# The opening norm of the next batch is moved into the last FFN of the current one, in a kernel of four interleaved streams

## The chip, the cores and the metric

The kernel runs on one core of a Trainium2 chip. The metric is device time in microseconds (us), the median of several executions. The engines are named TensorE (PE; PEld is its weight load), VectorE (DVE), ScalarE (ACT), GpSimd (POOL) and SyncE (SP, which here issues the DMAs).

## The reference

Sixteen batches of 256 tokens of width 128 go through one attention block and two layers, each of local attention and an FFN. All is float32.

```
x -> layer_norm -> q (8 heads of 64), one shared k and v -> l2norm(q), l2norm(k)
  -> softmax(16 q k^T) v -> Wout -> layer_norm -> x1 = x + that          (attention block)
t = layer_norm(x1)
two layers:  t += local_attention(shift(t))    (window 64, looks back one window, rotary)
             t += FFN(layer_norm(shift(t)))    (w1: 128 -> 2*341, a * gelu(g), w2)
out = x1 + layer_norm(t)
```

Only the first operation matters for the change: the layer norm of x depends on the input alone, and on nothing of the batch before.

## The kernel before, in words

Four streams each work through four batches (rounds k = 0 to 3), 16 in all. A stream has its own buffers, its own two banks of PSUM (`BK[:, 0]` and `BK[:, 1]`) and its own semaphores. On each engine every stream is a generator that is cut by `yield` into steps: 304 steps for a stream on TensorE, 308 on ScalarE, 280 on VectorE, 112 on GpSimd, 15 on SyncE, with a few more for the preparation of weights. In what order the steps of the four streams stand in an engine's instruction queue is written out by hand, one digit for each turn, in the strings `TURNS`: 1216 digits for TensorE, 1233 for ScalarE, 1124 for VectorE, 448 for GpSimd, 60 for SyncE. Each engine executes its queue strictly in that order, so a step that waits holds up the steps of other streams behind it.

The chain of one stream from batch to batch, with the lines of the profile: the last FFN's w2 product (TensorE, L1064) is added to the residual `h` (VectorE, L780). Then `last_norm` takes statistics of `h` (`stats`, L576 to L580), a variance (L585), a power on GpSimd (`norm_rstd`, L341), the normalization into `y` (L589), and the sum into `x1` (L791), which SyncE stores (L315). After it VectorE's `attention_block` of the next batch takes the statistics of `xin`, a second power follows on GpSimd, the normalization goes into the same `y`, TensorE transposes it (L821 through `transposes`), ScalarE copies it to `xT` (L401), and TensorE projects k and v (L870), then q (L872, L875). The input `xin` of the next batch is loaded by SyncE (L300) as soon as the current batch has written `x1` for the first time, in its attention block.

In the FFN (`layer_ffn`) TensorE shifts one half of `h` by a token (L1035), VectorE takes statistics of the shifted row and normalizes it, TensorE transposes it, ScalarE copies it (L512), TensorE computes three chunks of the hidden layer (L1051), ScalarE applies Gelu to each (L518), VectorE multiplies (L774), and TensorE multiplies by w2 (L1064). ScalarE needs a table load (L518, L485, L429) where it goes from Exp to Gelu or back.

Of the kernel before, what the change touches and what calls it, by code (L numbers as in the profile page):

```python
# [13 lines left out]
P = 128  # L14
TOK = 256
TILES = TOK // P
DIM = 128
# [18 lines left out]
OWN_LINKS = 45 + 2 * DEPTH  # L36
# [34 lines left out]
def sandwich_kernel(nc: bass.Bass, x, norm_g, Wq, Wkv, Wout, out_norm_g, wqkv, q_scale, k_scale, wo,  # L71
# [4 lines left out]
    with ExitStack() as ctx:  # L76
# [35 lines left out]
        st = per_stream(lambda s: sb(f"st{s}", [P, TILES, 2, 6]))  # L112
        aside = per_stream(lambda s: sb(f"aside{s}", [P, 1]))
# [73 lines left out]
        own = Signal("dve_own", OWN_LINKS)  # L187
        x1_ready = Signal("x1_written", 2)
        var_ready = Signal("variance_ready", 4 + DEPTH)
        rstd_ready = Signal("rstd_ready", 4 + DEPTH)  # L190
# [44 lines left out]
        def score_at(l, t, e):  # L235
            return HEADS + 2 * (l * TILES + t) + e

# [86 lines left out]
        def _(pool):  # L324
# [12 lines left out]
            def parts(s, k):  # L337
                def norm_rstd(n):

                    pool.wait_ge(var_ready[s], var_ready.at(k, n))  # L340
                    pool.tensor_tensor(rstd[s][:, :], arg[s][:, :], halfpow[:, 0:TILES],  # L341
                                       ALU.pow).then_inc(rstd_ready[s], 1)

                def attention_block():
                    yield
                    norm_rstd(0)
# [31 lines left out]
                def layer_ffn(l):  # L378
                    yield
                    norm_rstd(3 + l)  # L380

# [9 lines left out]
        def _(act):  # L391
# [3 lines left out]
            def parts(s, k):  # L395
                BK = ps[s]

                def attention_block():
                    yield
                    act.wait_ge(xT_ps[s], xT_ps.at(k, 0))  # L400
                    act.activation(xT[s][:, 1:TOK + 1], BK[:, 0, 0:TOK], copy).then_inc(xT_sb[s], 1)  # L401

                    yield
# [105 lines left out]
                def layer_ffn(l):  # L509
# [16 lines left out]
        def _(dve):  # L526
            dve.wait_ge(s_init, PRESETS)

# [34 lines left out]
            def parts(s, k):  # L563
                BK = ps[s]
                links = [0]

                def link(*instructions):

                    for ins in instructions:
                        ins.then_inc(own[s], 1)  # L570
                        links[0] += 1
                    dve.wait_ge(own[s], own.at(k, links[0] - 1))

                def stats(pieces):
# [13 lines left out]
                def normed(dst, src, t):  # L588
                    return dve.scalar_tensor_tensor(out=dst, in0=src, scalar=mv[s][:, t, 0:1],  # L589
                                                    in1=rstd[s][:, t:t + 1].broadcast_to(list(src.shape)),  # L590
                                                    op0=ALU.subtract, op1=ALU.mult)

                def attention_block():
# [4 lines left out]
                    yield  # L598
                    dve.wait_ge(s_ld[s], k * 16 + 16)
                    stats(lambda t: [xin[s][:, t, :]])  # L600
                    variance(1.0 + EPS, EPS * EPS)
                    yield
                    dve.wait_ge(rstd_ready[s], rstd_ready.at(k, 0))
                    for t in range(TILES):
                        ins = normed(y[s][:, t, :], xin[s][:, t, :], t)
                    ins.then_inc(y_ready[s], 1)
# [51 lines left out]
                    dve.wait_ge(rstd_ready[s], rstd_ready.at(k, 1))  # L658
# [8 lines left out]
                    dve.wait_ge(rstd_ready[s], rstd_ready.at(k, 2))  # L667
# [4 lines left out]
                def layer_attention(l):  # L672
# [14 lines left out]
                    def squared_norms(t, part):  # L687
# [3 lines left out]
                        if part == 0:  # L691
                            sums.then_inc(own[s], 1)
                            links[0] += 1
# [56 lines left out]
                def layer_ffn(l):  # L750
# [16 lines left out]
                    ins.then_inc(y_ready[s], 1)  # L767

# [13 lines left out]
                def last_norm():  # L782
# [5 lines left out]
                    dve.wait_ge(rstd_ready[s], rstd_ready.at(k, 3 + DEPTH))  # L788
# [4 lines left out]
                    assert links[0] == OWN_LINKS, links[0]  # L793
# [6 lines left out]
        def _(pe):  # L800
# [14 lines left out]
            def parts(s, k):  # L815
# [42 lines left out]

                def attention_block():
                    yield  # L860
                    pe.wait_ge(y_ready[s], y_ready.at(k, 0))
                    for t in range(TILES):
                        ins = transposes(BK[:, 0, cols(t)], y[s][:, t, :])
                    ins.then_inc(xT_ps[s], 1)
# [162 lines left out]
                def layer_ffn(l):  # L1027
# [38 lines left out]
                    ins.then_inc(out_ps[s], 1)  # L1066

# [5 lines left out]
def nothing():  # L1073
# [6 lines left out]
        "200133120213011213020323102013221300213301230120213321032013"  # L1080
    ),
    "gpsimd": (
        "0321001122331001000100111001212100303122220233231132233221200000033131311103202120022231331011322223"
        "1030300231331112322233030131001101001010012211022022223113023323122333033002303011101132212202012001"
        "3113332230123201130003233113223232303011000000111111002200222132131122033322313232000300323300013110"
        "1022211222310313112333233122303000211311223322033001010000111202000122112220112212133223333331200330"
        "011013301103102122120121022333303212320333323123"
    ),
    "scalar": (
        "0001012110232200313131121200121020312022330130031100321311031023022332233020013101003210010001011100"  # L1090
        "0111100200202000020212123322311122233201130231330203222212211321232323030110211002021020013133333133"
        "3013200012213310031300002132130011302010213302121112212201302312112122200233223122332301003101333333"
        "2302331031121032001110011030211222003312122311001210103123322320203331021323001232302010010203010131"
# [90 lines left out]
```

## Time and profile before

| | |
|---|---|
| median of 3 runs | 1022.24 us (1022.1 to 1024.68) |
| the profiled execution | 1026.69 us, its span 1024.9 us |
| mean granted TensorE clock | 0.985 |
| TensorE busy | 948.1 us (93%), weight loads 671.1 us (65%) |
| VectorE / ScalarE / GpSimd busy | 766.8 / 765.4 / 620.3 us |
| HBM traffic | 6.56 MB read, 2.10 MB written |

The span runs from the first to the last instruction. Busy time is the time covered by at least one instruction of an engine; matmuls overlap one another, so their durations sum to more than the time that they cover.

### The profile page before, as it was taken

The page shows a single profiled execution, that of the slowest core. Times are in us where ns is not written, and L with a number is a line of the kernel's source. Part 1 is how long each engine was busy: PE and PEld are TensorE (multiplying, and loading weights), DVE is VectorE, ACT ScalarE, POOL GpSimd, SP SyncE. Part 2 cuts the span into 40 slices and gives each one's busy share as a digit, 9 for nine tenths or more (in the row PEclk, how much of TensorE's full clock was granted, in tenths as well). Part 3 has the DMA queues.
Part 4 walks back from the last instruction along what each step waited for, and adds up shares of the span by engine and source line. Part 5 has one row for each costly group of instructions (what it writes and reads, how often), then busy time and mean ns, then how long its engine had stood idle before and what let it go on. Part 6 is the DMA issues. An engine that isn't in the chain of part 4 may idle for free.

```text
span 1024.9 us, 24661 instructions
## 1 busy us (share of the span) xinstructions
PE 948.1 (93%) x9496; PEld 671.1 (65%) x9496; DVE 766.8 (75%) x2268; ACT 765.4 (75%) x2163; POOL 620.3 (61%) x479
## 2 busy tenths in 40 slices
PE   5997889999998999999999999999899989998996
PEld 3664667667765666667776566777687656676775
DVE  5259967886758978887756989888756797797665
ACT  3745686899765778888797587888976568978883
POOL 5218775885523875778433668769732387758752
PEclk9999899999999999999999999999899999999999
DMA  6000110000000000000000011000000001000100
GB/s 195 2 2 1 32 32 2 12 22 17 7 2 12 23 17 19 9 23 12 22 1 7 1 32 28 12 12 22 12 12 6 1 12 27 3 11 2 32 12 21
DMA packets 16374, 18.63 MB, mean 18 GB/s; under 512 B 4437, under 2 KB 11393, under 8 KB 16257
## 3 DMA queue, kind: packets, MB, share of 16 engines
q1 hardware_dynamic: 16257, 17.06, 6.3%
q8 instruction: 75, 1.23, 0.5%
q14 instruction: 42, 0.34, 0.1%
HBM read 6.56 MB, written 2.10 MB: 8 GB/s over the span
## 4 chain that ended last, share of the span: by engine, by line
PE 65%; ACT 18%; DVE 13%; issue 2%; POOL 1%; DMA 0%; SPq 0%; POOLq 0%; DVEq 0%; ACTq 0%
PE ps L919 12%; PE ps L854 7%; PE ps L821 7%; ACT ta L485 7%; PE ps L842 6%; PE ps L1051 6%; PE ps L897 5%; PE ps L995 4%; PE ps L952 3%; PE ps L1064 3%; PE ps L1021 3%; PE ps L1011 2%; DVE nmax L710 2%; DVE ta L681 2%; DVE tb L684 2%
## 5 line engine op out<-in xcount | busy, mean ns | idle before, releaser
L341 POOL TENSOR_TENSOR rstd<-arg,halfpow 128x2 f32<-128x2 f32 x96 | 70.0, 731 | 233.1 <-DVE arg L585 170.2
L919 PE MATMUL ps<-wqkv_s,xT 128*128 128x512 f32 x384 | 201.2, 623 | 10.7 <-ACT xT L453 7.2
L485 ACT ACTIVATE ta<-ps,nmax 128x128 f32<-128x128 f32 x512 | 182.6, 388 | 26.2 <-DVE nmax L710 25.6
L363 POOL TENSOR_TENSOR ta<-ta,tb 128x512 f32<-128x512 f32 x128 | 165.8, 1307 | 55.5 <-DVE tb L684 55.1
L367 POOL TENSOR_TENSOR rn<-sm,halfpow 128x16 f32<-128x16 f32 x64 | 190.5, 2980 | 3.4 <-DVE sm L696 2.5
L374 POOL TENSOR_TENSOR ta<-ta,rsm 128x512 f32<-128x512 f32 x128 | 139.7, 1101 | 59.2 <-DVE rsm L715 58.9
L485 ACT ACTIVATION_READ_ACCUMULATOR ta<-ps,nmax 128x1 f32 x512 | 116.5, 228 | 0.0
L681 DVE TENSOR_TENSOR ta<-ps,tab 128x512 f32<-128x512 f32 x128 | 87.8, 686 | 30.0 <-ACT tc L462 29.6
L821 PE MATMUL ps<-ident,ta 128*128 128x128 f32 x672 | 98.8, 278 | 9.9 <-DVE ta L703 7.1
L710 DVE TENSOR_REDUCE nmax<-ps 128x4 f32<-128x512 f32 x128 | 84.2, 682 | 26.5 <-PE ps L952 25.9
L1051 PE MATMUL ps<-xT,w_s 128*128 128x256 f32 (+1 forms) x384 | 100.2, 390 | 2.9 <-ACT xT L512 2.7
L821 PEld LDWEIGHTS ps<-ident,ta 128*128 128x128 f32 x672 | 77.5, 142 | 36.8 <-DVE ta L703 15.5
L462 ACT ACTIVATE tc<-ps 128x512 f32<-128x512 f32 x128 | 76.3, 610 | 28.8 <-PE ps L919 16.1
L703 DVE TENSOR_TENSOR ta<-ta,rn 128x512 f32<-128x512 f32 x128 | 94.9, 762 | 0.8 <-POOL rn L367 0.5
L919 PEld LDWEIGHTS ps<-wqkv_s,xT 128*128 128x128 f32 x384 | 62.9, 195 | 45.4 <-issue 18.7
L429 ACT ACTIVATE ta<-ps 128x512 f32<-128x512 f32 x128 | 69.3, 606 | 30.5 <-PE ps L897 30.1
L350 POOL TENSOR_TENSOR rn<-sm,halfpow 128x9 f32<-128x9 f32 x32 | 57.4, 1802 | 49.6 <-DVE sm L614 49.2
L684 DVE TENSOR_TENSOR tb<-ps,tab 128x512 f32<-128x512 f32 x128 | 87.1, 680 | 0.0
L995 PE MATMUL ps<-ident,ta 128*128 128x128 f32 x512 | 78.2, 282 | 7.6 <-ACT ta L485 6.0
L689 DVE TENSOR_REDUCE ss<-tc 128x8 f32<-128x512 f32 x128 | 83.1, 673 | 0.0
L1051 PEld LDWEIGHTS ps<-xT,w_s 128*128 128x128 f32 (+1 forms) x384 | 64.1, 180 | 25.7 <-issue 7.9
L995 PEld LDWEIGHTS ps<-ident,ta 128*128 128x128 f32 x512 | 59.4, 144 | 31.5 <-ACT ta L485 13.6
(113 smaller groups left out, 1975.8 us busy)
## 6 DMA issues: line engine op xcount, KB each, us to landing
tb<-tb SPq DMA_DIRECT2D x64, 128.0 KB, 2.3
xin<-in_L_attn_x_dram SPq DMA_DIRECT2D x16, 128.0 KB, 2.2
out_dram<-x SPq DMA_DIRECT2D x16, 128.0 KB, 1.7
wqkv_s<-in_L_ffn_wqkv_dram SPq DMA_DIRECT2D x2, 768.0 KB, 7.4
w_raw<-in_L_ffn_w_dram SPq DMA_DIRECT2D x1, 682.0 KB
wo_s<-in_L_ffn_wo_dram SPq DMA_DIRECT2D x1, 512.0 KB, 9.8
wq_s<-in_L_attn_Wq_dram SPq DMA_DIRECT2D x1, 256.0 KB, 3.0
wout_s<-in_L_attn_Wout_dram SPq DMA_DIRECT2D x4, 64.0 KB
```

The source lines that it names most:

```text
L363: pool.tensor_tensor(t1[s][:, t, this], t1[s][:, t, this], t2[s][:, t, this], ALU.add).then_inc(qk_rot[s], 1)
L367: pool.tensor_tensor(rn[s][:, t, :], sm[s][:, t, :], halfpow[:, 0:2 * HEADS], ALU.pow).then_inc(rn_ready[s], 1)
L374: pool.tensor_tensor(probs, probs, rsm[s][:, t, e, :].unsqueeze(2).broadcast_to([P, PAIRS, P]), ALU.mult).then_inc(pn_ready[s], 1)
L485: ins = act.activation(pb[s][:, t, e, c, :], BK[:, e, cols(c)], ACT.Exp, bias=nmax[s][:, t, e, c:c + 1], accum_out=psm[s][:, t, e, c:c + 1])
L681: dve.tensor_tensor(t1[s][:, t, this].rearrange("p (h d) -> p h d", d=DH), heads, cs, ALU.mult)
L684: dve.tensor_tensor(t2[s][:, t, this].rearrange("p (h b d) -> p h b d", b=2, d=DH // 2), turned, sn, ALU.mult).then_inc(qk_t[s], 1)
L703: dve.tensor_tensor(by_head(qk[s][:, t, this]), by_head(t1[s][:, t, this]), rn[s][:, t, part * HEADS:(part + 1) * HEADS].unsqueeze(2).broa ...
L710: dve.tensor_reduce(nmax[s][:, t, e, :], BK[:, e, :].rearrange("p (c n) -> p c n", c=PAIRS), AX_X, ALU.max, negate=True).then_inc(mx_ready ...
L821: ins = pe.transpose(dst[:, cols(c)], src[:, cols(c)], ident[:, :])
L919: return pe.matmul(BK[:, bank, :], shifted(t), wqkv_s[l][:, part * INNER:(part + 1) * INNER], start=True, stop=True)
L995: ins = pe.transpose(BK[:, bank, cols(c)], pb[s][:, t, e, c, :], ident[:, :])
L1051: ins = pe.matmul(BK[0:n, c % 2, part * TOK:(part + 1) * TOK], w1_s[l][:, part * HID + c0:part * HID + c0 + n], xT[s][:, 1:TOK + 1], start ...
```

## The change

The norm and the turning (transposes and copy) of the next batch's x are taken out of `attention_block` for all rounds but the first and are put into `layer_ffn` of the last layer. They have buffers of their own: `z` in place of `y`, and `zst`, `zmv`, `zarg`, `zrstd` in place of `st`, `mv`, `arg`, `rstd`. On VectorE the statistics stand between the FFN's variance and its normalization, the normalization right after the FFN's; on GpSimd the power follows that of the FFN; on ScalarE the copy follows the last Gelu; on TensorE the transposes follow the w2 matmuls. The first kv projection of a batch now also waits for the residual of the batch before, since it writes the PSUM half from which that residual is read. The semaphore counts of the norms are renumbered (`norm_at`), and all five strings of `TURNS` are new, of the same lengths. The numbers and kinds of instructions are the same.

```diff
+        z = per_stream(lambda s: sb(f"z{s}", [P, TILES, DIM]))
+        zst = per_stream(lambda s: sb(f"zst{s}", [P, TILES, 2, 6]))
+        zmv = per_stream(lambda s: sb(f"zmv{s}", [P, TILES, 2]))
+        zarg = per_stream(lambda s: sb(f"zarg{s}", [P, TILES]))
+        zrstd = per_stream(lambda s: sb(f"zrstd{s}", [P, TILES]))
...
+        def norm_at(k, n):
+
+            if n == 0:
+                return NORMS * k if k else 1
+            return NORMS * k + 1 + n + (n == NORMS - 1 and k + 1 < ROUNDS)
...
 (GpSimd)
                 def layer_ffn(l):
                     yield
                     norm_rstd(3 + l)
+                    if l == DEPTH - 1 and k + 1 < ROUNDS:
+                        yield from opening(k + 1)
...
 (ScalarE)
+                def opening(q):
+                    yield
+                    act.wait_ge(xT_ps[s], xT_ps.at(q, 0))
+                    act.activation(xT[s][:, 1:TOK + 1], BK[:, 0, 0:TOK], copy).then_inc(xT_sb[s], 1)
...
                         act.activation(gate[s][0:n, c, :], BK[0:n, c % 2, TOK:2 * TOK], ACT.Gelu,
                                        bias=b1f[0:n, l, 1, c:c + 1]).then_inc(gate_sb[s], 1)
+                    if l == DEPTH - 1 and k + 1 < ROUNDS:
+                        yield from opening(k + 1)
...
 (VectorE)
+                def opening_stats(q):
+                    dve.wait_ge(s_ld[s], q * 16 + 16)
+                    stats(lambda t: [xin[s][:, t, :]], zst, zmv)
+                    dve.tensor_scalar(zarg[s][:, :], zmv[s][:, :, 1], 1.0 + EPS, EPS * EPS,
+                                      ALU.mult, ALU.add).then_inc(var_ready[s], 1)
+
+                def opening_normed(q):
+                    dve.wait_ge(rstd_ready[s], norm_at(q, 0))
+                    for t in range(TILES):
+                        ins = normed(z[s][:, t, :], xin[s][:, t, :], t, zmv, zrstd)
+                    ins.then_inc(y_ready[s], 1)
...
                     stats(lambda t: [h[s][:, t, 0:64], late[t]])
                     variance()
-                    yield
-                    dve.wait_ge(rstd_ready[s], rstd_ready.at(k, 3 + l))
+                    if l == DEPTH - 1 and k + 1 < ROUNDS:
+                        yield
+                        opening_stats(k + 1)
+                    yield
+                    dve.wait_ge(rstd_ready[s], norm_at(k, 3 + l))
                     for t in range(TILES):
                         normed(y[s][:, t, 0:64], h[s][:, t, 0:64], t)
                         ins = normed(y[s][:, t, 64:128], late[t], t)
                     ins.then_inc(y_ready[s], 1)
+                    if l == DEPTH - 1 and k + 1 < ROUNDS:
+                        yield
+                        opening_normed(k + 1)
...
 (TensorE)
+                def opening(q):
+                    yield
+                    pe.wait_ge(y_ready[s], y_ready.at(q, 0))
+                    for t in range(TILES):
+                        ins = transposes(BK[:, 0, cols(t)], z[s][:, t, :])
+                    ins.then_inc(xT_ps[s], 1)
...
                     pe.wait_ge(xT_sb[s], xT_sb.at(k, 0))
                     if k == 0:
                         pe.wait_ge(s_wd, FIRST_SCALED)
+                    else:
+                        pe.wait_ge(h_ready[s], h_ready.at(k - 1, 2 * DEPTH))
...
                     ins.then_inc(out_ps[s], 1)
+                    if l == DEPTH - 1 and k + 1 < ROUNDS:
+                        yield from opening(k + 1)
...
 (the first of the thirteen lines of TensorE's order)
-        "0020111023020311312102213021021033201301031013120310231100232323010011020130021002031211113000322020"
+        "0021012102003013101320103202101012101020100332130120103020320311002002111200312022311313001121232002"
```

## Rows read from the trace of the kernel before

**Rows 1.** The page: span, busy time of the engines, granted clock in 40 slices.

```profile
span 1024.9 us, 24661 instructions
PE 948.1 (93%) x9496; PEld 671.1 (65%) x9496; DVE 766.8 (75%) x2268; ACT 765.4 (75%) x2163; POOL 620.3 (61%) x479
PEclk9999899999999999999999999999899999999999
```

**Rows 2.** Busy time by window: start, middle, tail.

```profile
core 0: us, PE busy (x) PEld busy (x) DVE busy (x) ACT busy (x) POOL busy (x), PEclk, DMA share, GB/s
0.00:12.00 12.00, 1.33 (x5) 0.96 (x6) 5.68 (x32) 1.67 (x2) 6.16 (x35) 1.00 0.49 135
12.00:1012.50 1000.50, 940.59 (x9455) 665.00 (x9454) 753.89 (x2209) 761.94 (x2157) 612.76 (x442) 0.99 0.06 16
1012.50:1025.00 12.50, 6.20 (x38) 5.12 (x38) 7.19 (x28) 1.80 (x4) 1.39 (x2) 0.82 0.12 42
```

**Rows 3.** The page: shares of the engines in the chain that ended last.

```profile
PE 65%; ACT 18%; DVE 13%; issue 2%; POOL 1%; DMA 0%; SPq 0%; POOLq 0%; DVEq 0%; ACTq 0%
```

**Rows 4.** Timeline of one passage (start us, us, instructions), other streams' left out.

```profile
243.54 0.42 DVE L780 TENSOR_TENSOR h<-h,ps 128x256 f32<-128x256 f32 x1 [0.98 <-PE ps L1064]
...
244.91 0.48 DVE L576 BATCH_NORM_STATS2 st<-h 128x6 f32<-128x128 f32 x2
...
245.96 0.71 POOL L341 TENSOR_TENSOR rstd<-arg,halfpow 128x2 f32<-128x2 f32 x1 [0.17 <-DVE arg L585]
...
247.21 0.61 DVE L589 SCALAR_TENSOR_TENSOR y<-h,mv,rstd 128x128 f32<-128x128 f32 x2
...
248.46 0.41 DVE L791 TENSOR_TENSOR x<-x,y 128x256 f32<-128x256 f32 x1
...
248.79 0.48 DVE L576 BATCH_NORM_STATS2 st<-xin 128x6 f32<-128x128 f32 x2
...
249.84 0.70 POOL L341 TENSOR_TENSOR rstd<-arg,halfpow 128x2 f32<-128x2 f32 x1 [0.31 <-DVE arg L585]
...
250.57 0.61 DVE L589 SCALAR_TENSOR_TENSOR y<-xin,mv,rstd 128x128 f32<-128x128 f32 x2 [0.81 <-POOL rstd L341]
...
251.57 0.38 PE L821 MATMUL ps<-ident,y 128*128 128x128 f32 x2
...
251.99 0.39 ACT L401 ACTIVATE xT<-ps 128x256 f32<-128x256 f32 x1
...
252.68 0.61 PE L870 MATMUL ps<-wkv_s,xT 128*128 128x128 f32 x4
```

**Rows 5.** Windows over the ten stretches that hold the twelve passages, columns as before.

```profile
496.50:511.10 14.60, 12.56 (x174) 9.66 (x172) 11.48 (x46) 10.02 (x31) 5.12 (x7) 1.00 0.14 38
...
743.50:750.90 7.40, 7.37 (x70) 6.60 (x69) 3.50 (x18) 5.10 (x12) 3.52 (x4) 0.96 0.06 20
...
779.50:794.50 15.00, 15.00 (x166) 10.10 (x165) 8.94 (x42) 10.98 (x25) 2.86 (x5) 1.00 0.03 10
sum 95.50, PE 90.68 PEld 64.76 DVE 63.81 ACT 66.96 POOL 33.14; mean PE 9.07 PEld 6.48 DVE 6.38 ACT 6.70 POOL 3.31
```

**Rows 6.** Groups: busy us, mean ns of one, idle before.

```profile
L919 PE MATMUL ps<-wqkv_s,xT 128*128 128x512 f32 x384 | 201.2, 623 | 10.7 <-ACT xT L453 7.2 <-DVE tb L684 3.1
...
L518 ACT ACT_TABLE_LOAD x32 | 41.1, 1283 | 0.6
...
L485 ACT ACT_TABLE_LOAD x23 | 29.5, 1283 | 0.4
```

**Rows 7.** Waits of TensorE: us in total, times, longest.

```profile
PE ps L821 <- DVE y L589: 16.2, 10, 8.8
PE ps L919 <- ACT xT L453: 7.2, 8, 1.4
...
PE ps L1051 <- ACT xT L512: 2.7, 4, 1.2
```

**Rows 8.** The loads of later batches on SyncE's queue, duration ns.

```profile
L300 SPq DMA_DIRECT2D xin<-in_L_attn_x_dram x12: 333/394/592, 105.4 to 630.6; - x12
...
DMA to landing us min/median/max: 1.9/2.1/2.6
```

More of the change, by code:

```diff
@@ L35 @@
 PRESETS = 3 + 6 * STREAMS
-OWN_LINKS = 45 + 2 * DEPTH
+NORMS = 4 + DEPTH
 def shape_constants():
@@ L185, in at @@
                 return k * self.per + (n + 1)
-        own = Signal("dve_own", OWN_LINKS)
+        own = [sem(f"dve_own{s}") for s in range(STREAMS)]
         x1_ready = Signal("x1_written", 2)
-        var_ready = Signal("variance_ready", 4 + DEPTH)
-        rstd_ready = Signal("rstd_ready", 4 + DEPTH)
+        var_ready = Signal("variance_ready", NORMS)
+        rstd_ready = Signal("rstd_ready", NORMS)
         y_ready = Signal("normed_ready", 1 + DEPTH)
@@ L338, in norm_rstd @@
                 def norm_rstd(n):
-                    pool.wait_ge(var_ready[s], var_ready.at(k, n))
+                    pool.wait_ge(var_ready[s], norm_at(k, n))
                     pool.tensor_tensor(rstd[s][:, :], arg[s][:, :], halfpow[:, 0:TILES],
                                        ALU.pow).then_inc(rstd_ready[s], 1)
+                def opening(q):
+                    yield
+                    pool.wait_ge(var_ready[s], norm_at(q, 0))
+                    pool.tensor_tensor(zrstd[s][:, :], zarg[s][:, :], halfpow[:, 0:TILES],
+                                       ALU.pow).then_inc(rstd_ready[s], 1)
                 def attention_block():
-                    yield
-                    norm_rstd(0)
+                    if k == 0:
+                        yield from opening(0)
                     for t in range(TILES):
@@ L396, in parts @@
                 BK = ps[s]
+                def opening(q):
+                    yield
+                    act.wait_ge(xT_ps[s], xT_ps.at(q, 0))
+                    act.activation(xT[s][:, 1:TOK + 1], BK[:, 0, 0:TOK], copy).then_inc(xT_sb[s], 1)
                 def attention_block():
-                    yield
-                    act.wait_ge(xT_ps[s], xT_ps.at(k, 0))
-                    act.activation(xT[s][:, 1:TOK + 1], BK[:, 0, 0:TOK], copy).then_inc(xT_sb[s], 1)
+                    if k == 0:
+                        yield from opening(0)
                     yield
@@ L527, in _ @@
             dve.wait_ge(s_init, PRESETS)
+            links = [0] * STREAMS
             def scale_first_projections():
@@ L564, in parts @@
                 BK = ps[s]
-                links = [0]
                 def link(*instructions):
@@ L570, in link, with stats @@
                         ins.then_inc(own[s], 1)
-                        links[0] += 1
-                    dve.wait_ge(own[s], own.at(k, links[0] - 1))
-                def stats(pieces):
+                        links[s] += 1
+                    dve.wait_ge(own[s], links[s])
+                def stats(pieces, st=st, mv=mv):
                     link(*[dve.bn_stats(st[s][:, t, a, :], piece)
@@ L586, in variance, with normed @@
                                       ALU.mult, ALU.add).then_inc(var_ready[s], 1)
-                def normed(dst, src, t):
+                def normed(dst, src, t, mv=mv, rstd=rstd):
                     return dve.scalar_tensor_tensor(out=dst, in0=src, scalar=mv[s][:, t, 0:1],
@@ L597, in attention_block @@
                         scale_first_projections()
[L598 to L606, printed above, removed]
+                    if k == 0:
+                        yield
+                        opening_stats(0)
+                        yield
+                        opening_normed(0)
                     for t in range(TILES):
@@ L857, in four_heads, with opening @@
                     ins.then_inc(ao_ps[s], 1)
-                def attention_block():
[L860 to L864, printed above, removed]
+                def opening(q):
+                    yield
+                    pe.wait_ge(y_ready[s], y_ready.at(q, 0))
+                    for t in range(TILES):
+                        ins = transposes(BK[:, 0, cols(t)], z[s][:, t, :])
+                    ins.then_inc(xT_ps[s], 1)
+                def attention_block():
+                    if k == 0:
+                        yield from opening(0)
                     yield
@@ L1132 @@
+        "2211030023012012301223010220103301033012233103012331210213010202011003323232001011232102103101223010"
+        "3103132031231210332201100110122131332213231030310223302310002021222302301232003213113301031321202102"
+        "0123322310021012321331002200302233022323030113122021313113021030123303110012202331211322313233131123"
+        "2332322232333333"
     ),
```

92 lines of the change are left out of this document (44 added, 48 removed).

## The prediction

> **What bounds the kernel now.** I read the page first: the busy shares say that TensorE (PE) works 948.1 of 1024.9 us, VectorE and ScalarE three quarters of the span, GpSimd 61% [rows 1]. So TensorE is the engine to watch, and no change here takes a single instruction from it. The second view, the window table, says where its 77 us of idle time lie: 10.7 of the first 12 us and 6.3 of the last 12.5 us are start and tail, and 59.9 us are spread over the 1000.5 us between [rows 2]. No order of the middle can win more than these 59.9 us of plain idle time. But "busy" is softer than it looks: the 384 projection matmuls of 512 columns last 623 ns each, 239 us if laid end to end, and cover 201.2 us [rows 6], because each overlaps its neighbour wherever the next one could start in time. A step that has to wait for another engine drains the array first, and that drain is booked as busy. Third, the chain of waits back from the last instruction: 65% TensorE, and some 33% on ScalarE, VectorE and GpSimd together [rows 3]. The kernel is thus mostly bound by TensorE's throughput and, for about a third of the chain, by latency between engines.
>
> [...]
>
> **The change part by part.** *What is moved.* In each of 4 streams, between two batches, the old order on one stream is: residual of the last FFN (L780), statistics and variance of the last norm, GpSimd's power, the normalization, the sum into x1, and only then the statistics of the next x, another power, another normalization, two transposes, ScalarE's copy, and the kv projection. The first such passage can be followed in the timeline [rows 4]: L780 ends at 243.96, the kv projection begins at 252.68: 8.7 us. Of these some 5.8 us are work: statistics to variance 0.97 (244.91 to 245.88), power 0.71, normalization 0.61, sum 0.41; again 0.97 (248.79 to 249.76), 0.70, 0.61, transposes 0.38, copy 0.39. The rest is time in which the step stands in a queue behind other streams. There are 3 passages in each of 4 streams. The ten stretches that hold all twelve sum to 95.5 us; two of them (14.6 and 15.0 us) hold two overlapping passages, so the eight single ones average (95.5 - 29.6)/8 = 8.2 us [rows 5].
>
> After the change the kv projection needs, after L780, only the semaphore of that residual (it frees the PSUM half that the FFN wrote), about 0.3 us, the time that rows 4 show from the copy's end (252.38) to the projection's start (252.68). So up to 7.9 us leave each passage, 24 us of each stream's 1020. The last norm, its sum and the store stay, now beside the next batch's projections; their next consumer is the x1 of the next batch, which is written at the far end of its attention block, so they are covered.
>
> *What is added ahead.* The same instructions now stand in the last FFN. On VectorE the opening statistics (0.97 us) lie between the FFN's variance and its normalization, where the stream waits 0.7 us for GpSimd's power anyway, so at most 0.3 us is new on the path. The opening's normalization (0.61 us) stands after the FFN's and before the first product with the gate; that product must first wait for transposes, copy, w1 matmuls and a Gelu, so it is covered. GpSimd gets its 0.7 us power earlier; it is 61% busy. TensorE's transposes (0.38) and ScalarE's copy (0.39) follow the FFN's last matmuls and do not hold them back: they run while VectorE forms the residual. For VectorE's in-order queue each of the inserted steps delays other streams by the same amount as before, only at another time. The x loads are issued on SyncE's queue long before: the last one starts at 630.6 us, lands in 2.1 us [rows 8], and the first passage after it begins at 743.5 us [rows 5]; opening it a few us sooner meets no DMA. The wait for it therefore holds up nobody behind it on VectorE. New buffers (z, zst, zmv, zarg, zrstd) cost no time. I charge 0.5 us per passage for what is added (bounds: 0, all covered; 1.6, both VectorE steps on the path), leaving about 7.4.
>
> *The new orders.* All five orders of turns are rewritten. Whether they use the freedom can be counted. In TensorE's order, between the FFN's last matmuls and the next kv projection of the same stream stood on average 10.7 turns of other streams (8.4 up to the transposes, 2.3 from there); in the new one 3.7 (1.3 and 2.4). One turn is worth 1024.9/1216 = 0.84 us, so 7 turns are 5.9 us for each passage, and 18 us for a stream. ScalarE's orders alternate between Exp and Gelu equally often (32 runs of each), so the 1.28 us table loads stay as many; 55 of them stand in two groups [rows 6]. Against the orders: the turns between the shift matmul and the transposes of the normed FFN input grow from 6.7 to 9.1 in the first FFN and from 5.3 to 7.8 in the second, so part of what the passage gives back is laid out as slack elsewhere.
>
> *From a stream's saving to the span.* What TensorE does in the passages now decides. In the ten stretches it is busy 90.68 of 95.50 us, idle only 5.0% [rows 5], less than the 6.0% of the whole middle (59.9 of 1000.5). The other streams cover most of the passage already. The saved latency is worth something only where the chain is not on TensorE, which is 35% of it: 0.35 x 3 x 7.4 = 7.8 us from the latency view, 0.35 x 3 x (5.9 - 0.5) = 5.7 us from the turns. I take 7 us. The profiled execution took 1026.69 us (span 1024.9 and 1.8 around it), 4.4 above the median of 1022.24, so the sum reads 1026.7 - 7 = 1019.7 for a profiled execution and 1022.2 - 7 = 1015 for a median.
>
> **The rivals.** *Hidden anyway* (1022, from 1019.2 to 1025.3). TensorE is 95% busy in the passages, so the stream that comes earlier only stands in its queue. For it: the idle share above. Against it: drains are booked as busy, and 33% of the chain is on other engines.
>
> *The whole latency comes out* (998 to 1005). If TensorE has real room, as the 239 against 201 us hint, the slowest stream sets the end and all of 3 x 7.9 = 24 us leave: 1022 - 24 = 998. Against it: TensorE is plainly occupied through the middle, and the four streams share it. [...]
>
> *Slower: the new TensorE order packs a stream's own steps together* (1026 to 1035). Its place is TensorE's in-order queue. I count 205 turns in the old order that follow directly on a turn of the same stream and 221 in the new. Where such a pair depends on a copy by ScalarE or a product by VectorE, TensorE waits at the head of its queue with all other streams behind it: such waits cost 7.2/8 = 0.9 and 2.7/4 = 0.7 us each in the trace, and those for a normed y 16.2 us in ten, the longest of them 8.8 [rows 7]. Sixteen more at 0.8 us are 12.8 us; not all pairs depend, and the gain of 7 would be set against it. At 9 such waits the gain of 7 us is used up, from 13 on the kernel is slower by 3 us or more; with all 16 waiting and no gain left it is 1022 + 12.8 = 1035. For it: a rewritten order need not hold on the chip. Against it: many such pairs are two projections or two halves of one sum and wait for nothing.
>
> **How the numbers follow.** Chances: my forecast (1007 to 1019) 0.45; the whole latency 0.10; hidden 0.22; slower 0.23. About 0.3%, 3 us, is what a measurement of this kernel can tell from no change, so faster is 0.55, same 0.22, slower 0.23. The predicted time is 1015. The range must leave out no more than 2 in 10: from 1001, which cuts off most of the full-latency case, to 1029, which takes in the milder half of the slower one. The forecast's own range is 1007 to 1019.
>
> **What would show it.** Right: the kv projection (L870 before) starts within about 1 to 3 us of the end of the second FFN's residual in all twelve passages, the opening transposes lie ahead of that residual's end, TensorE's idle time in the middle falls from 60 to near 53 us or its busy time falls by a few us with the same 9496 matmuls, and table loads remain as many. Wrong in one way: passages short, idle and span unchanged. Wrong in another: new waits of TensorE on copies and normed values, above all around the FFN's transposes, worth more than 7 us.

## The result, and the profile after

The changed kernel takes 1015.61 us (median of 4 runs, 1015.16 to 1015.93), the kernel before 1022.17 us in the same comparison (4 runs, 1021.8 to 1024.68). The ratio is 0.993, with a 95% interval from 0.9917 to 0.9942: faster by 0.7%. The profiled execution took 1015.93 us. Its page answers to [rows 1] and, in the line that begins with PE 57%, to [rows 3]:

```profile
span 1014.1 us, 24677 instructions
...
PE 943.4 (93%) x9496; PEld 662.7 (65%) x9496; DVE 772.4 (76%) x2268; ACT 766.8 (76%) x2163; POOL 617.2 (61%) x479
...
PEclk9999999999999999999999999999999999999999
...
PE 57%; ACT 26%; DVE 13%; issue 2%; POOL 0%; DMA 0%; SPq 0%; POOLq 0%; ACTq 0%; DVEq 0%
```

The matmuls are as many as before. The span is 10.8 us shorter, 4.7 us of it TensorE's busy time and 6.1 us its idle time. The granted clock rose from 0.985 to 0.995: no slice at 8 is left. Not all of the 10.8 us is the new schedule. TensorE's clock stood at its lower level (1.2 of 2.4 GHz) for 33.5 us of the span before and for 11.4 us after. A matmul of 512 columns takes 592 ns (median) at the full clock and 1059 to 1061 ns at the lower one, and outside these stretches their mean is 614 ns before and 612 after. The old orders show the same at another clock: in the kernel of the third experiment below (old code, old orders, the opening's work left out) the span was 1021.8 us at a clock of 0.991, and its page has

```profile
PE 943.8 (92%) x9496; PEld 667.7 (65%) x9496; DVE 752.1 (74%) x2244; ACT 765.4 (75%) x2163; POOL 613.2 (60%) x479
```

TensorE is thus busy there as long as in the changed kernel, but idle for 78.0 us; before it was 76.8, and in the changed kernel it is 70.7. So the fall of the busy time goes with the clock, and that of the idle time, 6.1 us, with the change. The profiled execution of before was also 4.4 us above its median. By window, answering to [rows 2]:

```profile
core 0: us, PE busy (x) PEld busy (x) DVE busy (x) ACT busy (x) POOL busy (x), PEclk, DMA share, GB/s
0.00:12.00 12.00, 1.17 (x4) 0.81 (x5) 5.01 (x31) 1.67 (x2) 5.34 (x34) 1.00 0.49 134
12.00:1000.00 988.00, 935.63 (x9456) 656.83 (x9454) 758.54 (x2205) 762.87 (x2156) 609.73 (x442) 1.00 0.06 17
1000.00:1014.10 14.10, 6.59 (x39) 5.04 (x38) 8.89 (x36) 2.28 (x5) 2.09 (x3) 0.91 0.11 37
```

Idle time in the middle is 988.0 - 935.63 = 52.4 us, against 59.9. Next comes the first passage of stream 0 in the timeline, the one of [rows 4], other streams left out (L818 is the residual L780, L858 the transposes L821, L421 the copy L401, L913 the kv projection L870, L829 the sum L791):

```profile
240.30 0.60 DVE L613 SCALAR_TENSOR_TENSOR z<-xin,zmv,zrstd 128x128 f32<-128x128 f32 x2
...
246.89 0.39 PE L858 MATMUL ps<-ident,z 128*128 128x128 f32 x2
247.10 0.42 DVE L818 TENSOR_TENSOR h<-h,ps 128x256 f32<-128x256 f32 x1 [0.22 <-PE ps L1107]
248.01 0.40 ACT L421 ACTIVATE xT<-ps 128x256 f32<-128x256 f32 x1
248.68 0.61 PE L913 MATMUL ps<-wkv_s,xT 128*128 128x128 f32 x4
249.32 0.28 ACT L430 ACTIVATE tc<-ps 128x128 f32<-128x128 f32 x1 [0.22 <-PE ps L913]
...
249.60 0.61 DVE L613 SCALAR_TENSOR_TENSOR y<-h,mv,rstd 128x128 f32<-128x128 f32 x2 [0.81 <-POOL rstd L353]
...
250.76 1.07 DVE L829 TENSOR_TENSOR x<-x,y 128x256 f32<-128x256 f32 x1
```

The normed x is ready 6 us before its transposes, which start before the residual; the projection begins 1.2 us after the residual's end (before: 8.7), the last norm goes on beside it, and ScalarE reads the projection's result at once. In ten of the twelve passages the opening's transposes start ahead of the residual's end, as here; in the two others they start 0.4 and 1.9 us behind it. The windows from each residual's end to the kv projection are now twelve, one for each passage (compare [rows 5]):

```profile
247.50:248.70 1.20, 1.19 (x12) 1.00 (x11) 1.12 (x8) 1.20 (x8) 0.00 (x0) 1.00 0.00 0
...
751.30:755.20 3.90, 3.90 (x46) 2.86 (x44) 3.52 (x14) 2.51 (x6) 2.12 (x2) 1.00 0.10 34
...
sum 20.20, PE 20.15 PEld 15.28 DVE 15.70 ACT 15.04 POOL 5.42; mean PE 1.68 PEld 1.27 DVE 1.31 ACT 1.25 POOL 0.45
```

A passage takes 1.7 us on the mean (0.3 to 3.9). Counted singly in the same way, the twelve of before took 9.3 us (7 to 13). Last, TensorE's waits, answering to [rows 7], and the groups of [rows 6] (L962 is L919 of before, L541 and L508 are L518 and L485):

```profile
PE ps L858 <- DVE z L613: 9.0, 1, 9.0
PE ps L1038 <- ACT ta L508: 7.6, 14, 1.8
PE ps L962 <- DVE tb L716: 5.5, 8, 1.5
PE ps L858 <- DVE ta L735: 5.1, 10, 1.0
...
PE ps L962 <- ACT xT L476: 3.3, 6, 1.0
```

```profile
L962 PE MATMUL ps<-wqkv_s,xT 128*128 128x512 f32 x384 | 199.1, 615 | 9.5 <-DVE tb L716 5.5
...
L541 ACT ACT_TABLE_LOAD x32 | 41.1, 1283 | 0.6
L508 ACT ACT_TABLE_LOAD x26 | 33.4, 1283 | 0.5
```

The wait of 9.0 us is the kernel's start (8.8 before, then put down to y). Apart from it, the waits for normed rows (y, z, and the few booked under h) fell from 7.4 + 1.2 = 8.6 us to 1.4 + 1.7 = 3.1 us.

### The profile page after: what moved, and what is told of

Its sections match the earlier page's. It is cut to its first block, busy times and chain, and to the rows that moved or that the text cites. A ratio compares the mean times of both kernels' runs of the same rounds, so it can differ in the third digit from the quotient of the medians.

```text
span 1014.1 us, 24677 instructions
## 1 busy us (share of the span) xinstructions
PE 943.4 (93%) x9496; PEld 662.7 (65%) x9496; DVE 772.4 (76%) x2268; ACT 766.8 (76%) x2163; POOL 617.2 (61%) x479
## 4 chain that ended last, share of the span: by engine, by line
PE 57%; ACT 26%; DVE 13%; issue 2%; POOL 0%; DMA 0%; SPq 0%; POOLq 0%; ACTq 0%; DVEq 0%
ACT ta L508 10%; PE ps L962 9%; PE ps L891 7%; PE ps L879 6%; PE ps L858 6%; PE ps L940 5%; PE ps L1094 5%; PE ps L1038 3%; PE ps L995 3%; PE ps L1107 3%; ACT ta L452 2%; DVE ta L713 2%; PE ps L1054 2%; DVE tb L716 2%; PE ps L1064 2%
## 5 line engine op out<-in xcount | busy, mean ns | idle before, releaser
L381 POOL TENSOR_TENSOR ta<-ta,tb 128x512 f32<-128x512 f32 x128 | 165.1, 1299 | 99.2 <-DVE tb L716 99.0
L962 PE MATMUL ps<-wqkv_s,xT 128*128 128x512 f32 x384 | 199.1, 615 | 9.5 <-DVE tb L716 5.5
L508 ACT ACTIVATE ta<-ps,nmax 128x128 f32<-128x128 f32 x512 | 182.8, 387 | 22.7 <-DVE nmax L742 21.8
L385 POOL TENSOR_TENSOR rn<-sm,halfpow 128x16 f32<-128x16 f32 x64 | 189.4, 2961 | 8.3 <-DVE sm L728 7.4
L392 POOL TENSOR_TENSOR ta<-ta,rsm 128x512 f32<-128x512 f32 x128 | 140.0, 1102 | 59.9 <-DVE rsm L747 59.7
L353 POOL TENSOR_TENSOR rstd<-arg,halfpow 128x2 f32<-128x2 f32 x80 | 58.0, 725 | 180.4 <-DVE arg L609 119.5
L508 ACT ACTIVATION_READ_ACCUMULATOR ta<-ps,nmax 128x1 f32 x512 | 115.9, 226 | 0.0
L858 PE MATMUL ps<-ident,ta 128*128 128x128 f32 x672 | 98.9, 278 | 6.0 <-DVE ta L735 5.1
L858 PEld LDWEIGHTS ps<-ident,ta 128*128 128x128 f32 x672 | 76.7, 142 | 38.1 <-issue 16.6
L485 ACT ACTIVATE tc<-ps 128x512 f32<-128x512 f32 x128 | 76.7, 610 | 23.3 <-PE ps L962 16.0
L735 DVE TENSOR_TENSOR ta<-ta,rn 128x512 f32<-128x512 f32 x128 | 93.5, 757 | 0.0
L452 ACT ACTIVATE ta<-ps 128x512 f32<-128x512 f32 x128 | 71.6, 601 | 28.9 <-PE ps L940 28.5
L962 PEld LDWEIGHTS ps<-wqkv_s,xT 128*128 128x128 f32 x384 | 61.6, 191 | 43.6 <-issue 18.8
L1038 PE MATMUL ps<-ident,ta 128*128 128x128 f32 x512 | 78.3, 280 | 9.1 <-ACT ta L508 7.6
L523 ACT ACTIVATE tc<-ps 128x512 f32<-128x512 f32 x128 | 75.4, 619 | 7.0 <-PE ps L1038 6.8
L1038 PEld LDWEIGHTS ps<-ident,ta 128*128 128x128 f32 x512 | 56.9, 141 | 34.0 <-ACT ta L508 20.4
```

What stands on the lines that cost most here:

```text
L381: pool.tensor_tensor(t1[s][:, t, this], t1[s][:, t, this], t2[s][:, t, this], ALU.add).then_inc(qk_rot[s], 1)
L385: pool.tensor_tensor(rn[s][:, t, :], sm[s][:, t, :], halfpow[:, 0:2 * HEADS], ALU.pow).then_inc(rn_ready[s], 1)
L392: pool.tensor_tensor(probs, probs, rsm[s][:, t, e, :].unsqueeze(2).broadcast_to([P, PAIRS, P]), ALU.mult).then_inc(pn_ready[s], 1)
L452: act.activation(pa[s][:, c % 2, e, :, :].rearrange("p b n -> p (b n)"), BK[:, e, :], ACT.Exp, scale=SIM_SCALE).then_inc(p_sb[s], 1)
L508: ins = act.activation(pb[s][:, t, e, c, :], BK[:, e, cols(c)], ACT.Exp, bias=nmax[s][:, t, e, c:c + 1], accum_out=psm[s][:, t, e, c:c + 1])
L735: dve.tensor_tensor(by_head(qk[s][:, t, this]), by_head(t1[s][:, t, this]), rn[s][:, t, part * HEADS:(part + 1) * HEADS].unsqueeze(2).broa ...
```

## The experiments

Three theories stood against each other. *The move*: the shorter chain of a stream gives the time by itself. *The passage*: what counts is that TensorE's next projection comes early. *The orders*: the move only permits a better order, and the time comes when the queues of all engines are laid out for it. Ratios are to the kernel before on the same chip; its median was 1026.2 us beside the first four kernels, 1024.58 beside the next four, 1025.98 beside the three after them and 1026.4 beside the last. It varies more from run to run (1022.0 to 1027.9) than the changed kernel's variants (1014.6 to 1016.5), so that the gain reads 6.6 us in the first comparison and about 10 in these. Most of that spread goes with the granted clock. Executions of one kernel, us, by their mean granted clock:

| clock | kernel before | changed kernel | moved code, old orders | with the projection forward |
|---|---|---|---|---|
| 0.983, 0.984 | 1026.59 to 1027.94 | | 1035.64 | 1042.09 |
| 0.991 | 1022.5 to 1024.48 | | 1031.24 | 1035.12 to 1035.88 |
| 0.994 to 0.996 | 1022.0, 1023.0 | 1015.16 to 1015.93 | | 1032.49 |

Over the 49 executions of the kernel before in these comparisons a clock lower by 0.001 goes with some 0.5 us more. Set against that line at equal clock, the changed kernel gains 6 us, and the rest of the 10 is clock. All 16 executions with the new orders (the changed kernel and its variants in the third and fourth experiment) had 0.994 or more, all 49 of before 0.994 or less. Whether the new orders bring the higher clock about was not tested.

**The moved code in the old orders.** Only the opening's turns are put to their new places; every other turn stands as in the old strings, the kv projection included.

```diff
 code of the changed kernel
 TURNS: old strings; in each batch but the first of a stream
-  last norm, x1, opening (statistics | power | normed | transposes | copy), kv
+  opening (statistics | power | normed) in the last FFN, its transposes behind the last w2 turn,
+  its copy a few turns behind the last Gelu; then last norm, x1, kv
```

> The change's code with the old orders: in each of the five orders only the turns of the opening are moved (VectorE's right behind the FFN's statistics and normalization, GpSimd's behind the FFN's power, TensorE's behind the w2 matmuls, ScalarE's five turns behind the last Gelu); every other turn stands as before. Theory A (the prediction: the shorter passage itself gives the time back, 0.35 of it): 1014 to 1018 us. Theory B (the kv projections keep their old turns, so the freedom is not used; the gain is that of the rewritten orders): 1021 to 1028 us.

Measured: 1032.49 us, ratio 1.007 (1.0049 to 1.0092), slower than before. The first passage:

```profile
241.45 0.39 PE L858 MATMUL ps<-ident,z 128*128 128x128 f32 x2
241.65 0.42 DVE L818 TENSOR_TENSOR h<-h,ps 128x256 f32<-128x256 f32 x1 [0.98 <-PE ps L1107]
243.57 0.38 ACT L421 ACTIVATE xT<-ps 128x256 f32<-128x256 f32 x1
...
253.52 0.61 PE L913 MATMUL ps<-wkv_s,xT 128*128 128x128 f32 x4
...
254.77 0.27 ACT L430 ACTIVATE tc<-ps 128x128 f32<-128x128 f32 x1
```

xT is ready at 243.95 and the projection waits for nothing but its turn, 9.6 us more. The passages are 9.7 us on the mean. The move in these orders gives nothing and costs 0.7%. The first theory, with 1014 to 1018, is out. The 1021 to 1028 of the other was too low as well: the kernel is 6 us above its control. Where these 6 us arise is not shown.

**The projection brought forward, in TensorE's order alone.** This parts the second theory from the third.

```diff
 TURNS["tensor"] of the kernel above, one of its changed lines
-        "2013031330132330320332002031312012002013310201211213002131200001232211212030123123111320302330232113"
+        "2013031330132330320332002031312012002013310201211213002131200001232021121230123123111320310233023213"
```

> The moved code in the old orders again (the kernel that took 1032.5 us, passages of 9.7 us on the mean), with one thing more: in TensorE's order alone the first kv turn of every later batch is brought forward, by 6.5 turns of other streams on the mean, to four turns behind its opening transposes. The orders of the other engines stay. If the length of the passage is what costs (the prediction's view by latency), the passages fall to some 3 to 5 us, and with about 5 us less in each of three passages of a stream, times 0.35, the kernel gains some 5 us on the one of the old orders: 1025 to 1029. If what pays is that all engines' orders carry the gain onward, the passages fall as much, but what follows the projection still stands in its old place on VectorE and ScalarE, and the time stays at 1032 or rises to 1037, since TensorE may now wait at the head of its queue for a residual or a copy.

Measured: 1035.46 us, ratio 1.0099 (1.0071 to 1.0127). The passages fell to 3.3 us on the mean (0.5 to 7.3), and the time did not: 3 us more than in the kernel above, with intervals that overlap. At equal clock (the table above) it is some 4 to 6 us more. The same place in its timeline:

```profile
242.11 0.42 DVE L818 TENSOR_TENSOR h<-h,ps 128x256 f32<-128x256 f32 x1 [0.98 <-PE ps L1107]
244.03 0.38 ACT L421 ACTIVATE xT<-ps 128x256 f32<-128x256 f32 x1
...
245.12 0.61 PE L913 MATMUL ps<-wkv_s,xT 128*128 128x128 f32 x4
...
253.77 0.27 ACT L430 ACTIVATE tc<-ps 128x128 f32<-128x128 f32 x1
```

The projection comes 8.4 us earlier, and ScalarE picks its result up 1.0 us earlier: its own turn for that is where it was. The gain ends in the next queue, and so it does in all twelve passages: from the end of the residual to ScalarE's first operation on the projection (L430) it is 10.5 us on the mean in the kernel above, 11.1 here and 3.2 in the changed kernel. In the changed kernel ScalarE is there 0.64 us after the projection's start (249.32 against 248.68).

**The opening's arithmetic left out.** In the old kernel and in the changed one, for all batches but the first: statistics, power and normalization of x are left out, small memsets give the signals in their place; transposes, copy and all turns stay.

```diff
 (VectorE, GpSimd, batches after the first)
-  stats(...xin...), variance / tensor_scalar; power; normed(...) twice
+  memset(aside) .then_inc(var_ready); memset(aside2) .then_inc(rstd_ready); memset(aside) .then_inc(y_ready)
```

> The kernel before, but in rounds 1 to 3 the opening's statistics, power and normalization are left out (memsets of some 60 ns carry the semaphores; the next batch is computed from a wrong y). The passage is 2.1 us shorter in the old orders. Theory A: 0.35 x 3 x 2.1 = 2.2 us faster than before, about 1020. Theory B: the kv projection's turn comes when it comes; 1020.5 to 1022.5.

> The changed kernel, with the same arithmetic of the opening left out in rounds 1 to 3 (a wrong z is projected). It measures what the inserted work still costs where it stands now. If it is covered, as predicted (at most 0.5 us a passage, 0.35 x 3 x 0.5 = 0.5 us): 1014.5 to 1015.6. Rival (both VectorE steps lie on the path of the FFN and its 1.6 us a passage count in full, 4.8 us a stream): 1009 to 1012.

Measured: old kernel 1024.27 us, 0.9987 (0.9975 to 0.9999); changed kernel 1015.8 us, 0.9905 (0.9886 to 0.9924), the same as the changed kernel itself. The work put into the last FFN is thus covered, to within the half microsecond that separates such medians. For the old kernel the time alone decides nothing: it gains 1.3 us with an interval from 0.1 to 2.6, at equal clock 0.7, and the first theory asked for 2.2, the other for at most 1.7. Its trace tells more. Its opening is reduced to memsets of 0.06 us, and its passages stay at 9.2 us:

```profile
242.81 0.42 DVE L795 TENSOR_TENSOR h<-h,ps 128x256 f32<-128x256 f32 x1 [0.98 <-PE ps L1079]
...
248.93 0.06 DVE L617 MEMSET aside<- 128x1 f32 x1 [0.55 <-POOL aside L349]
...
250.86 0.38 PE L836 MATMUL ps<-ident,y 128*128 128x128 f32 x2
...
251.27 0.39 ACT L406 ACTIVATE xT<-ps 128x256 f32<-128x256 f32 x1
...
251.97 0.61 PE L885 MATMUL ps<-wkv_s,xT 128*128 128x128 f32 x4
```

The flag stands at 248.99, the transposes start 1.9 us later, when their turn comes. Here the chain loses work, and the passage lasts as long as the turns written between its ends.

**One buffer.** The changed kernel with its new orders, but with the normed x back in `y`, and two waits that this needs.

```diff
-        z = per_stream(lambda s: sb(f"z{s}", [P, TILES, DIM]))
+        z = y
...
+                    if q:
+                        dve.wait_ge(xT_ps[s], xT_ps.at(q - 1, 3 * DEPTH))
...
+                    if k + 1 < ROUNDS:
+                        dve.wait_ge(xT_ps[s], xT_ps.at(k + 1, 0))
```

> The changed kernel with its new orders, but z is y again: the opening's normalization also waits until TensorE has transposed the FFN's y, and the last norm's normalization waits until TensorE has transposed the opening's. If the buffers of their own are what makes the room: 3 us or more slower than the changed kernel, since VectorE's queue would stop twice in each passage. If the orders already place these steps after the releases: 1015 to 1016, as the changed kernel.

Measured: 1015.61 us, 0.9903 (0.9883 to 0.9924). Same time, as the second of the two expectations had it: a `z` of its own is not what pays; only `zmv` and its companions were not tried together with `mv`.

**The same search of orders for both codes.** To see what the move is worth when neither code is held to one hand-written order, all five strings were searched by moving single turns, each candidate laid out with the durations that the traces show; the old code began with its old orders, the moved one with those of the first experiment. Two searches (a, b, the second with more trials), four kernels. Only the strings differ, as in the first line of TensorE's in search a:

```diff
-        "0020111023020311312102213021021033201301031013120310231100232323010011020130021002031211113000322020"
+        "0010121323030211101021220321020331203101031013102310321120032323000113210011002003022111011030320202"
```

> The code before, not a line changed but the five orders. They come from a search that starts at the old orders and moves single turns, 500,000 trials, and keeps what shortens the sum of the steps laid out one behind the other with the durations and back-to-back intervals of the trace before. Laid out so, the orders of before give 1023 us and these 972. Theory B (the orders carry the gain, with or without the move): below 1010 us, and so below the changed kernel's 1015.6. Rival (without the move the chain of each stream is the limit, 24 us too long, and no order mends it): not below 1015. Rival 2 (an order fitted to laid-out durations does not hold on the chip): 1020 or more.

> The changed code, with orders from the same search of the same length, which starts at the orders of the kernel with the old orders and the opening's turns moved. Laid out: 963.5 us, 8 less than its partner without the move. If the move is worth something of its own, this is 5 to 12 us faster than the partner; if TensorE hides all of it, the two agree within 3 us.

> As the first searched one (old code), with another seed and 1,800,000 trials; laid out 954.9 us. By theory B below the shorter search's time. It also tells how far two searches of the same code lie apart.

> As the second searched one (changed code), another seed, 1,800,000 trials; laid out 945.6 us, 9 less than its partner. If the move is worth something of its own, 5 to 12 us faster than the partner; otherwise within 3 us.

| | old code | moved code | difference |
|---|---|---|---|
| search a | 1086.83 (1.0606: 1.0587 to 1.0625) | 1069.35 (1.0431: 1.0406 to 1.0456) | 17.5 us |
| search b | 1070.6 (1.0456: 1.0434 to 1.0477) | 1052.82 (1.0284: 1.0264 to 1.0303) | 17.8 us |

All four were laid out at 946 to 972 us and came out 106 to 116 us above that, so as orders they failed, as the second rival of the first expectation had it. The pairs differ by more than the 5 to 12 us expected. In both the moved code is the faster, and so it was laid out (by 8.5 and 9.3 us). But two searches of the same code lie 16 us apart, as much as a pair, so the size of the difference says little of the move. One part of the failure can be read. VectorE's sum L703 (L735 in the moved code) with both sources in SBUF is 762 ns on the mean before, 990 in search a with the old code:

```profile
L703 DVE TENSOR_TENSOR ta<-ta,rn 128x512 f32<-128x512 f32 x128 | 94.9, 762 | 0.8 <-POOL rn L367 0.5
```

```profile
L821 PE MATMUL ps<-ident,ta 128*128 128x128 f32 x672 | 102.1, 281 | 25.7 <-DVE ta L703 24.5
...
L703 DVE TENSOR_TENSOR ta<-ta,rn 128x512 f32<-128x512 f32 x128 | 123.8, 990 | 2.6 <-POOL rn L367 2.5
```

TensorE waits 24.5 us for this operation there, against 7.1 before. What stretches it is the last section's matter.

**A search that keeps those operations apart.** Again for both codes, with one rule more: VectorE's two-source operations and GpSimd's large ones are laid out as excluding each other. The search differs in a second thing: it judges each order by the mean over three settings of the hand-over times. A third kernel starts from the changed kernel's own orders. The edit is again to the strings alone (first line of TensorE's, old code):

```diff
-        "0020111023020311312102213021021033201301031013120310231100232323010011020130021002031211113000322020"
+        "0001213120230130112102210321020331203101031013102313201120032323001010012100310320101221131000320210"
```

> The code before with orders from a third search (400,000 trials from the old orders), which now also lays out what the first searched kernels showed: a VectorE operation with two SBUF operands that starts during a large GpSimd operation ends 0.55 us after it, and a GpSimd operation that starts during such a one waits for it. The search keeps them apart, and judges each order by the mean over three settings of the hand-over times. Laid out 975 us, where the first search gave 972 and ran in 1087. If these collisions are what broke the searched orders: clearly below the orders of before, 985 to 1010. If it is the tightness of a searched order as such: again above 1040.

> The changed code, same search, started at the orders with the opening's turns moved alone; laid out 971.5 us, 3.5 less than its partner in the old code (4.7 less in the search's own mean). If the move is worth something of its own in good orders: 3 to 10 us faster than the partner. If only poor orders profit from it (17.5 and 17.8 us in the two pairs before): within 3 us of the partner.

> The changed code, same search, started at the changed kernel's own orders; laid out 969.4 us. A candidate that beats both kernels if the layout holds: 975 to 1005, and within 5 us of the other changed-code run, which tells how much of a pair's difference is the luck of a search.

Measured: old code 1036.66 us, 1.0103 (1.0085 to 1.0121); moved code 1033.18 us, 1.0076 (1.0063 to 1.0089); from the new orders 1031.82 us, 1.0058 (1.0041 to 1.0074). The first and the last did not come out where expected (985 to 1010 or above 1040; 975 to 1005). The differences did: 3 to 10 us for the pair, at its lower end, and at most 5 between the two kernels with the moved code. In the old code the operation is down to 730 ns:

```profile
L703 DVE TENSOR_TENSOR ta<-ta,rn 128x512 f32<-128x512 f32 x128 | 89.8, 730 | 0.6 <-POOL rn L367 0.3
```

The new search takes 34 to 50 us off the old code's searched orders, and still no searched order reaches the kernel before. The pair differs by 3.5 us, the two kernels with the moved code by 1.4. Layouts at 969 to 975 us came out 56 to 61 us longer (spans); laid out as in searches a and b, the orders of before give 1023 us, and their span is 1024.9. Why the layout holds for those and not for searched ones stays open.

**What was not run.** The old code was never run with the new orders, its opening's turns put back. The short passages need the move, since 5.8 us of work stand between the residual and the projection in the old code [rows 4], and the changed kernel's passages take 1.7. Whether orders as good as the new ones exist for the old code elsewhere in the batch, and how much of the 6 us they would give, is not shown.

## Why the prediction came out as it did

The total is right: 1015 forecast, 1015.61 measured. The way from the passages to the total is not, and that matters more than the number.

*The passage.* Predicted 8.2 to 0.3 us, seen 9.3 to 1.7. (The 8.2 is the mean of the eight single passages; the four overlapping ones are longer.) The saving, 7.6 us, lies between the count by latency (7.9) and the count by turns (5.9). The projection starts within 0.3 to 3.9 us of the residual's end, where about 1 to 3 was foretold. The transposes were to lie ahead of that end in all; they do in ten of twelve.

*What is added.* I charged 0.5 us per passage. Leaving the arithmetic out changed the time by less than 0.5 us, so the charge is near its lower bound, 0, and not near the upper one. New buffers at no cost held, and a `z` of its own was not needed for the gain.

*From a stream's saving to the span.* This step failed. It took the latency saved as worth the share of the chain that is not on TensorE, 0.35 x 3 x 7.4 = 7.8 us. (The three other engines' shares in [rows 3] add up to 32%, not 33.) A factor of that sort would have to hold for the move in any order. The first experiment has the opening off the chain and is 0.7% slower; the one with the projection forward saves 6.4 us of each passage and gains nothing by it, where the factor asked for 0.35 x 3 x 6.4 = 6.7 us. Pairs of searched orders differed by 17.5, 17.8 and 3.5 us. No one factor fits these: each engine runs a fixed order, and in the passages followed above a step that is ready early waits for its turn, on this engine or on the next. That 0.35 gave 7 was luck of size.

*Where the saving went.* Three passages give back 3 x 7.6 = 22.8 us of a stream on the mean. The streams' last sums ended at 1001, 1018, 1019 and 1023 us before and at 998, 1003, 1008 and 1012 after, 3 to 15 us sooner and 10 on the mean, some 5 of it by the higher clock (0.995 against 0.985). So more than half of what the passages gave is spent elsewhere in the same stream. I had counted longer gaps ahead of the FFN's transposes as a place for it; whether they alone hold it was not measured.

*TensorE.* Idle time in the middle was to fall from 60 to near 53 us, or busy time by a few us. Idle time is 52.4. Busy time fell by 4.7, with the 512-column matmuls at 615 ns in place of 623, but that goes with the granted clock, as the section on the result shows, and says nothing for the mechanism. In the first experiment, with the old orders, the middle has 66.2 us idle (1006.0 long, 939.80 busy), so the move in the old orders does not bring it down. Table loads were to remain as many: 64 and 64.

*The rivals.* Hidden anyway is what holds of the move in the old orders, with 0.7% on top; in the kernel as changed it does not. The whole latency did not come out: no stream kept 24 us. The Trainium skill (page "Perfetto Trace Analysis", section "Identifying the Most-Contended Engine") has the busy share of weight loads, and not that of matmuls, as one measure of how close TensorE is to its roofline. The two differ here, 65% against 93%. The room that 65% leaves did not turn into time when latency was taken out in the second experiment. The slower rival rested on new pairs of one stream's turns, with waits for copies. The waits for xT in front of L962 fell from 7.2 to 3.3 us, those for normed rows from 8.6 to 3.1; those for the probabilities at L1038 rose from 6.0 to 7.6 and those for `tb` from 3.1 to 5.5. New waits worth 7 us did not arise: counting pairs without asking what each waits for said nothing.

## What to carry to other kernels

Where every engine runs a hand-written order, shortening one stream's chain may free nothing until the turns behind it are moved as well. Here moving them on TensorE alone was not enough; the new orders of all engines gave the time. Before crediting a saving, look for what the freed step was waiting for: in the timeline, a step that starts without a wait shown, long after its inputs, waits for its turn. Judge a move together with its order, and test it by keeping one and changing the other. Compare executions at equal granted clock before reading a gain of a few us, or a fall of TensorE's busy time.

## What the runs showed of the hardware

VectorE and GpSimd hold each other up in a way that I had not put into any cost. When a VectorE operation with two SBUF sources starts while a large GpSimd `tensor_tensor` runs, it is finished only its own whole length after that one's end, less 0.13 us. From the changed kernel:

```profile
250.51 2.22 POOL L392 TENSOR_TENSOR ta<-ta,rsm 128x512 f32<-128x512 f32 x2 [0.94 <-DVE rsm L747]
...
250.76 1.07 DVE L829 TENSOR_TENSOR x<-x,y 128x256 f32<-128x256 f32 x1
```

The first of the two L392 ends at 251.55; the sum, 0.41 us long where nothing holds it [rows 4], lasts 1.07 us and ends at 251.83, which is 251.55 - 0.13 + 0.41. It goes the other way too. From the moved code in search b:

```profile
336.51 2.98 POOL L381 TENSOR_TENSOR ta<-ta,tb 128x512 f32<-128x512 f32 x2
...
337.68 2.36 DVE L735 TENSOR_TENSOR ta<-ta,rn 128x512 f32<-128x512 f32 x2
...
339.45 3.35 POOL L385 TENSOR_TENSOR rn<-sm,halfpow 128x16 f32<-128x16 f32 x1
```

The first L735 (337.68 to 338.36) holds up the second L381, which lasts 1.73 us in place of 1.29 and ends at 339.48; that one holds up the second L735, 1.76 us in place of 0.68, to 340.03; and this holds up the power L385, 3.35 us in place of 2.91. Three operations in a row each wait for the one before. VectorE operations with a source in PSUM are not stretched (none in the traces before, after and of search a with the old code), and two-source ones that start beside one of GpSimd's powers are not either: 72 do so before, and none grows by 0.1 us. A small one with a single SBUF source can be held as well: L609, which writes `arg` from `mv`, takes 0.17 us alone and is stretched seven times in the changed kernel, by up to 1.09 us. Over a run, the excess of the VectorE instructions that last more than 0.1 us above the median of their own line and shape adds up to 16.5 us (34 of them) before, 25.8 us (46) after, and 70.0 us (99) in the old code of search a. The changed kernel is thus faster although it has more of this.

The Trainium skill, page "SBUF — State Buffer", section "Summary: rules for kernel authors", says that of a VectorE operation with two SBUF inputs and a GpSimd operation that reads SBUF, the second to issue is blocked until the first finishes. The traces agree, with their 0.13 us, except that VectorE operations beside GpSimd's powers on 2 to 16 columns were not held. That the orders which keep the large ones apart run 34 to 50 us shorter fits it (the excess is 16.3 us there), but those orders differ in other ways as well.
